# A decoder layer with routed experts: additions straight to the output with an index bound, and the first stage's loads and context projections in another order

## The chip, the cores and the metric

The kernel runs on one core of a Trainium2 chip. The metric is the device time of one execution in microseconds (us). Every duration below comes from one profiled execution of the kernel before or from its three timed runs.

## The reference, cut to what matters

One decoder layer over 2048 tokens of width 256, in float32, in three stages: gated linear attention with a running state, cross attention over 1601 context rows, and a feed-forward part in which each token goes to 4 of 16 experts.

```python
x = x + attn(layernorm(x), Wq, Wk, Wv, Wo, Wg1, Wg2, norm_w)      # stage 1: 16 heads, chunks of 64
x = x + xattn(layernorm(x), ctx_1024, ctx_1024, W_q, b_q, W_k, b_k, W_v, b_v, W_o, b_o)
x = x + ffn(layernorm(x), keys, w1, b1, w2, b2, rw, rb)
# ffn: logits -> top_k(4) -> softmax weights w; out = sum_k w_k * (gelu(x @ w1[e]^T + b1[e]) @ w2[e]^T + b2[e])
```

## The kernel before, in words

Each engine has an instruction list of its own, written out by hand; the only order between engines is that of semaphores. TensorE is `pe`, VectorE `dve`, ScalarE `act`, GpSimd `pool`, and SyncE (`sp`) issues nearly all transfers, one after the other.

**Stage 1.** Tokens are cut into NB = 4 blocks of 512 columns, x being held transposed (`x_t`). The opening does the norm of block 0 alone: `mean(0)` and `variance(0)` on TensorE (L603, L611), `centred(0)` and `normalised(0)` on VectorE (L438, L447), `squares(0)` and `deviations(0)` on ScalarE (L310, L314). Beside it the keys of the cross attention are projected in four quarters of 416 context rows: `context_keys(i)` (L719, eight products into two PSUM banks), copied and squared on ScalarE (L389), the squares summed by head in `key_lengths(i)` (L728), the longest taken in `longest_key(i)` (L543). Then `keys(0, f)` (L617) gives the raw keys of block 0, `key_maximum` (L452) their maximum, `exp_keys` (L334) their exponentials `ek`. SyncE copies `ek` into doubled rows `ekd` with 32 transfers a block (`doubled_keys`, L225), GpSimd multiplies them by the rotation table into `kf` (`rotated_keys`, L269), lays out values (`padded_values`) and splits a quarter of the context keys into three bfloat16 parts (`key_parts`, L284). The block loop of TensorE (L757) begins with `queries(0, 0)`, after the longest keys of all four quarters (`k_lmax`, L754); its `scores(i, 0)` (L660) needs all four parts of `kf`.

SyncE issues the loads in this order: the whole of `const` (six tables; the first, `mean_w`, is what the norm needs), the first block of `x_t`, `a_wk`, the whole of `ctx_t`, `x_wk`, `x_bk`, six weights, `rope`, the rest of `x_t`, five more weights (L238 to L248).

**Stage 2** is the cross attention, four blocks of 52 steps. Beside it, for each finished block, the residual rows are written by GpSimd to a DRAM tensor `y_rows` (L1365), the normed rows to `xn_rows` (L1372), and the tokens are sorted by expert into slots of 128. `y_rows` and `xn_rows` have 128 rows more than there are tokens; slots that hold no token point to those. They are filled with zeros by SyncE (L1302, L1303).

**Stage 3** runs over TILES = 79 tiles of 128 slots, whatever the routing; the slots of all experts are packed, so tiles without tokens stand last. For each tile GpSimd gathers rows (`gather`, L1382), TensorE turns them and multiplies by `w1` and `w2` (L1861, L1869), VectorE adds a bias and scales (L1697, L1699), and GpSimd adds the tile to `y_rows` by an indirect transfer that accumulates (`add`, L1391). Each addition waits until the one before has landed (`s_add`, L1395); VectorE waits for the landing of the addition one tile back (L1700). After the last one SyncE copies `y_rows` to the output (L1354 to L1356).

Of the kernel before, what the change touches and what calls it, by code (L numbers as in the profile page):

```python
# [7 lines left out]
ALU = mybir.AluOpType  # L8
# [7 lines left out]
P = 128  # L16
N = 2048
# [59 lines left out]
def decoder_layer(nc, d):  # L77


    with ExitStack() as ctx:  # L80
# [3 lines left out]
        def sem(name):  # L84
            return ctx.enter_context(nc.semaphore(name))
# [20 lines left out]
        ld_x0, ld_x, ld_const, ld_rope, ld_aw, ld_xw, ld_ctx, out_done = (sem(s) for s in (  # L106
            "ld_x0", "ld_x", "ld_const", "ld_rope", "ld_aw", "ld_xw", "ld_ctx", "out_done"))
# [45 lines left out]
        with ExitStack() as st, nc.Block() as block:  # L153
# [51 lines left out]
            s_wos = sema("wos")  # L205
# [30 lines left out]
            @block.sync  # L236
            def _(sp):
                sp.dma_start(const[:, :, :], d["const"]).then_inc(ld_const, 16)  # L238
                sp.dma_start(x_t[:, :, 0:BLK], d["x_t"][:, :, 0:BLK]).then_inc(ld_x0, 16)
                sp.dma_start(a_wk[:], d["a_wk"]).then_inc(ld_wk, 16)  # L240
                for dst, name in ((ctx_t, "ctx_t"), (x_wk, "x_wk"), (x_bk, "x_bk")):
                    sp.dma_start(dst[:], d[name]).then_inc(ld_ctx, 16)
                for dst, name in ((a_wv, "a_wv"), (a_wg1, "a_wg1"), (a_wq, "a_wq"), (a_wg2, "a_wg2"), (a_wo, "a_wo"), (a_nw, "a_nw")):
                    sp.dma_start(dst[:], d[name]).then_inc(ld_aw, 16)
                sp.dma_start(rope[:, :], d["rope"]).then_inc(ld_rope, 16)
                sp.dma_start(x_t[:, :, BLK:N], d["x_t"][:, :, BLK:N]).then_inc(ld_x, 16)
# [3 lines left out]
                sp.wait_ge(k_neg, 1)  # L250
                sp.dma_start(n_dram.rearrange("(p n) -> p n", p=P), minus[:]).then_inc(k_out, 16)
                for i in range(NB):
                    sp.wait_ge(kp1, i + 1)
                    sp.wait_ge(kp2, i + 1)
                    for n in range(3):
                        sp.dma_start(k_dram[n].rearrange("(t p) n -> p t n", p=P)[:, :, i * KPART:(i + 1) * KPART],
                                     kp[:, n]).then_inc(k_out, 16)
                    if i + 1 < NB:
                        doubled_keys(sp, i + 1)
                sp.wait_ge(k_out, 16 + 16 * 3 * NB)  # L260
                sp.dma_start(k_first[SHIFT:SHIFT + 1], n_dram[0:4 * KEYS].rearrange("(o h n) -> o h n", o=1, h=4)).then_inc(k_row[0], 16)
                for r in range(NPR):
                    sp.wait_ge(k_row[0], 16 * (r + 1))
                    sp.dma_start(k_first[r * HD:(r + 1) * HD],
                                 k_dram[K_PART[r]].rearrange("(h j) n -> j h n", j=HD)[:, 0:4, 0:KEYS]).then_inc(k_row[0], 16)

            @block.gpsimd
            def _(pool):
# [28 lines left out]
                pool.memset(v_hd[:], 0.0).then_inc(set_up, 1)  # L297
                pool.memset(minus[:], -1.0).then_inc(k_neg, 1)
                pool.wait_ge(set_up, 6)
                pool.wait_ge(ld_rope, 16)  # L300
# [8 lines left out]
            def _(act):  # L309
# [127 lines left out]
            def _(dve):  # L437
# [108 lines left out]

                dve.memset(eps_ln[:], LN_EPS).then_inc(set_up, 1)
                dve.memset(eps_rms[:], RMS_EPS).then_inc(set_up, 1)
                dve.memset(ones[:], 1.0).then_inc(set_up, 1)
                dve.memset(ngm[:], 0.0).then_inc(set_up, 1)  # L550
                dve.memset(zz[:, :, BLK - 1:BLK], 1.0).then_inc(set_up, 1)
                dve.wait_ge(set_up, 6)
                dve.memset(st8[:], 0.0).then_inc(s_wos, 1)
                dve.memset(v_pl[:, :, D:D + 64], 0.0).then_inc(s_wos, 1)
                dve.wait_ge(ld_const, 16)
                dve.wait_ge(ld_x0, 16)
                centred(0)
                normalised(0)
                dve.wait_ge(ld_aw, 16 * 6)
# [3 lines left out]
                key_maximum(0, 0)  # L563
                longest_key(0)
                key_maximum(0, 1)
                longest_key(1)
                longest_key(2)
                longest_key(3)
                dve.wait_ge(ld_rope, 16)
                dve.wait_ge(ld_x, 16)  # L570
# [31 lines left out]
            def _(pe):  # L602
# [153 lines left out]
                pe.wait_ge(ld_x, 16)  # L756
# [81 lines left out]
        y_rows = nc.dram_tensor("y_rows", (N + P, D), F32, kind="Internal").ap()  # L838
# [3 lines left out]
        with ExitStack() as st:  # L842
# [413 lines left out]
            nc.clear_and_free_semaphores(a_sems)  # L1256
            s_xout, s_scat, s_etile = (sem("r_" + n) for n in ("xout", "scat", "etile"))
# [32 lines left out]
            def _(sp):  # L1290
# [12 lines left out]
                sp.dma_start(y_rows[N:N + P], x2r[:, 1]).then_inc(s_zout, 16)  # L1303
# [51 lines left out]
                sp.dma_start(d["out"].rearrange("o n c -> (o n) c"), y_rows[0:N]).then_inc(out_done, 16)  # L1355
                sp.wait_ge(out_done, 16)  # L1356

            @block.gpsimd
            def _(pool):
# [18 lines left out]
                pool.wait_ge(s_zout, 32)  # L1378
# [106 lines left out]
            def _(dve):  # L1485
# [36 lines left out]
                def residual_rows(j):  # L1522
                    dve.wait_ge(s_zout, 32)
# [432 lines left out]
```

## Time and profile before

| what | value |
|---|---|
| three timed runs | 1305.41, 1306.72, 1309.56 us; median 1306.72 |
| the profiled execution | 1309.25 us, of which 1307.5 us are its span, from the first to the last instruction |
| stage 1, stage 2, stage 3 | roughly to 200 us, to 710 us, to the end |
| TensorE busy | 94% of the span |
| TensorE in the first 20 us | 17.43 of 20 us, at the lower rate for much of it |
| from the last TensorE product to the end | some 15 us |

A profile row gives start and duration in us, the engine, the line of the kernel, the operation, what is written and read, and how many instructions are merged. In brackets stands how long the engine was idle before, and what ended that. SPq rows are transfers being issued; what is moved lands later.

### The profile page before, as it was taken

The numbers are of one execution on the slowest core, as the hardware profiler recorded it, in microseconds if no ns is written. First come the engines' busy times: TensorE is split into PE (matmuls) and PEld (weight loads), VectorE is DVE, ScalarE is ACT, GpSimd is POOL, SyncE is SP. The second block draws the span as 40 slices with busy tenths as digits, with TensorE's granted clock in tenths as the row PEclk, the third lists the DMA queues.
The fourth block names the chain that finished last, engine by engine and source line by source line (L and its number), as shares of the span: only waits on it lengthen the run. The fifth ranks groups of instructions, "written<-read, shape, count | busy, mean of one in ns | idle before, by whom it ended". The sixth has DMA issues, their size and how long they took to land.

```text
span 1307.5 us, 29863 instructions
## 1 busy us (share of the span) xinstructions
PE 1231.3 (94%) x10812; PEld 827.8 (63%) x10812; DVE 418.1 (32%) x840; ACT 669.5 (51%) x1218; POOL 373.5 (29%) x402
## 2 busy tenths in 40 slices
PE   6899999999999999999972999999999999999995
PEld 2456556433333333333331999999999999999994
DVE  2688776831133224323531111111111111111110
ACT  3432442599989989989950333333333333333331
POOL 1332330000002221030165334333333333333331
PEclk9899989999999999999985999999999999999998
DMA  6111111840001001000052746557225621526223
GB/s 239 41 34 49 36 48 38 188 107 14 22 19 46 14 22 36 29 14 18 18 210 98 260 131 200 177 154 242 55 32 136 194 40 32 169 64 201 32 36 81
DMA packets 51125, 116.85 MB, mean 89 GB/s; under 512 B 11522, under 2 KB 34642, under 8 KB 43714
## 3 DMA queue, kind: packets, MB, share of 16 engines
q1 hardware_dynamic: 32676, 90.73, 21.3%
q0 software_dynamic: 18368, 24.98, 10.1%
q8 instruction: 58, 0.95, 0.3%
q14 instruction: 23, 0.19, 0.0%
HBM read 203.98 MB, written 23.07 MB: 174 GB/s over the span
## 4 chain that ended last, share of the span: by engine, by line
PE 73%; ACT 2%; issue 2%; DVE 2%; POOL 1%; DMA 1%; POOLq 0%; DVEq 0%; ACTq 0%
PE psum L1861 22%; PE psum L1869 21%; PE psum L1745 14%; PE psum L1734 12%; ACT pr L1446 2%; PE psum L1852 1%; POOL slot_rows L1376 1%; PE psum L1759 1%; PE psum L1095 0%; PE psum L1882 0%; PE psum L1788 0%; PE psum L1779 0%; DMA y_rows<-q_room,idx 0%; PE psum L1059 0%; PE psum L1074 0%
## 5 line engine op out<-in xcount | busy, mean ns | idle before, releaser
L1474 ACT ACTIVATE q_room<-psum,arena 128x128 f32<-128x128 f32 x632 | 180.2, 368 | 423.3 <-PE psum L1861 423.3
L1446 ACT ACTIVATE pr<-psum 128x1024 f32<-128x1024 f32 (+1 forms) x416 | 383.1, 1077 | 24.6 <-PE psum L1734 24.5
L1861 PEld LDWEIGHTS psum<-q_room,arena 128*128 128x128 f32 x2528 | 294.6, 192 | 5.6 <-issue 0.9
L1861 PE MATMUL psum<-q_room,arena 128*128 128x128 f32 x2528 | 295.2, 275 | 1.2 <-DVE q_room L1690 1.2
L1869 PE MATMUL psum<-arena,q_room 128*128 128x256 f32 x1264 | 285.8, 380 | 0.0
L1869 PEld LDWEIGHTS psum<-arena,q_room 128*128 128x128 f32 x1264 | 234.4, 190 | 28.3
L1745 PE MATMUL psum<-pr,v_pad 128*32 128x512 f32 (+1 forms) x1664 | 222.2, 602 | 2.4 <-ACT pr L1446 1.8
L1396 POOL DMA_INDIRECT y_rows<-q_room,idx x79 | 125.5, 1589 | 302.1 <-DVE q_room L1699 258.5
L1734 PE MATMUL psum<-q_room,arena 97*32 97x512 bf16 (+1 forms) x2448 | 165.0, 379 | 0.0
L1734 PEld LDWEIGHTS psum<-q_room,arena 97*32 97x32 bf16 (+1 forms) x2448 | 72.4, 96 | 119.9 <-issue 88.3
L1697 DVE TENSOR_TENSOR yb<-psum,arena 128x256 f32<-128x256 f32 x79 | 33.6, 425 | 251.9 <-PE psum L1869 251.9
L1690 DVE COPY q_room<-psum 128x256 f32<-128x256 f32 x79 | 33.6, 425 | 242.2 <-PE psum L1852 242.2
L1388 POOL DMA_INDIRECT q_room<-xn_rows,idx x79 | 79.8, 1011 | 60.4 <-POOL idx L1384 58.9
L1376 POOL DMA_INDIRECT slot_rows<-entry,slot_i x64 | 62.7, 980 | 107.5 <-DVE slot_i L1609 89.2
L1745 PEld LDWEIGHTS psum<-pr,v_pad 128*32 128x32 f32 (+1 forms) x1664 | 36.1, 108 | 79.5 <-ACT pr L1446 75.1
L1488 DVE COPY arena<-psum 128x512 f32<-128x512 f32 x16 | 11.1, 692 | 199.7 <-PE psum L1745 199.7
L1365 POOL DMA_DIRECT2D y_rows<-ctx_t x4 | 3.5, 866 | 249.6 <-DVE ctx_t L1531 244.8
L1384 POOL COPY idx<-slots 128x1 uint32 x79 | 58.1, 735 | 4.9 <-issue 4.9
L272 POOL TENSOR_TENSOR kf<-ekd,rope 128x512 f32<-128x512 f32 x16 | 21.9, 1368 | 127.0 <-DMA ekd<-ek 127.0
L1734 PE MATMUL psum<-q_room,kk_room 97*32 97x512 bf16 (+1 forms) x816 | 54.6, 379 | 0.9 <-DVE v_pad L1012 0.6
L1734 PEld LDWEIGHTS psum<-q_room,kk_room 97*32 97x32 bf16 (+1 forms) x816 | 23.3, 96 | 43.1 <-issue 30.7
L1495 DVE RECIPROCAL arena<-arena 128x512 f32<-128x512 f32 x15 | 50.3, 3353 | 0.5
(228 smaller groups left out, 976.5 us busy)
## 6 DMA issues: line engine op xcount, KB each, us to landing
arena<-in_f_w_dram SPq DMA_DIRECT2D x81, 1028.0 KB
arena<-in_f_w_dram SPq DMA_DIRECT2D x81, 1024.0 KB
q_room<-q_parts SPq DMA_DIRECT2D x96, 64.0 KB
ekd<-ek SPq DMA_DIRECT2D x128, 32.0 KB, 2.0
arena<-k_parts SPq DMA_DIRECT2D x18, 200.1 KB, 7.1
q_parts<-arena SPq DMA_DIRECT2D x12, 256.0 KB, 4.9
k_parts<-kp SPq DMA_DIRECT2D x12, 208.0 KB, 2.3
y_rows<-ctx_t POOLq DMA_DIRECT2D x4, 512.0 KB, 3.5
```

The lines of the kernel that those rows point to most:

```text
L1376: pool.indirect_dma_start(out=slot_rows, out_offset=bass.IndirectOffsetOnAxis(ap=slot_i[:, c, k:k + 1].bitcast(U32), axis=0), in_=entry[:, ...
L1384: pool.tensor_copy(idx[:, a:a + 1], slots[:, bass.ds(at, 1)].bitcast(U32)).then_inc(s_idx, 1)
L1388: pool.indirect_dma_start(out=xg[:, a % 4], out_offset=None, in_=xn_rows, in_offset=bass.IndirectOffsetOnAxis(ap=idx[:, a:a + 1], axis=0)) ...
L1396: pool.indirect_dma_start(out=y_rows, out_offset=bass.IndirectOffsetOnAxis(ap=idx[:, a:a + 1], axis=0), in_=yt[:, a % 2], in_offset=None, ...
L1446: act.activation(pr[0:rows, step % 3, 2 * e:2 * e + 2, :], psum[0:rows, b:b + 2, :], ACT.Exp).then_inc(s_ex, 1)
L1474: act.activation(hid[:, a, f, :], psum[:, 2 * a + b, (f % 4) * P:(f % 4 + 1) * P], ACT.Gelu, bias=w1[:, a, KD * F + f:KD * F + f + 1]).the ...
L1495: dve.reciprocal(rden, rden).then_inc(s_rd, 1)
L1690: dve.tensor_copy(xgt[:, a], psum[:, 6 + a, 0:D].rearrange("p (k t) -> p k t", k=KD)).then_inc(s_xgt, 1)
L1734: mm = pe.matmul(psum[r:r + part, 2 * (p % 3) + j, :], key_rows(h)[0:SHIFT + 1, kt * P + r:kt * P + r + part], q_op[0:SHIFT + 1, h, :], st ...
L1745: mm = pe.matmul(psum[32 * j:32 * j + 32, 6, :], v_pad[0:rows, kt, 4 * g + j, :], pr[0:rows, (GR * i + n) % 3, j, :], start=kt == 0, stop= ...
L1861: mm = pe.matmul(psum[:, 2 * a + b, (f % 4) * P:(f % 4 + 1) * P], w1[:, a, k * F + f * P:k * F + (f + 1) * P], xgt[:, a, k, :], start=k == ...
L1869: mm = pe.matmul(psum[:, 4 + a, 0:D], hid[:, a, f, :], w2[:, a, f, :], start=f == 0, stop=f == FF - 1)
```

## The change

- The output tensor itself takes the place of `y_rows`: residual rows and additions go to it. It has no spare rows, so the additions carry an index bound (`bounds_check=N - 1`, and an index beyond it is no error). The zero fill of the spare rows, its wait, and the copy at the end are gone.
- The loads are issued in another order, with `ctx_t` in two pieces (the first quarter, and the rest) and `const` in two (the first table, and five).
- On TensorE five products of ones come first, then `context_keys(0)`, then the norm; `context_keys(2)` and `(3)` and the `key_lengths` are moved too. ScalarE and VectorE follow the same order; `a_wos` is computed later. The engines no longer wait for the GpSimd fill of `v_hd` at the start.

```diff
             def _(sp):
-                sp.dma_start(const[:, :, :], d["const"]).then_inc(ld_const, 16)
+                sp.dma_start(x_wk[:], d["x_wk"]).then_inc(ld_ctx, 16)
+                context(0, slice(0, KPART))
+                sp.dma_start(const[:, 0:1, :], d["const"][:, 0:1, :]).then_inc(ld_x0, 16)
                 sp.dma_start(x_t[:, :, 0:BLK], d["x_t"][:, :, 0:BLK]).then_inc(ld_x0, 16)
+                sp.dma_start(x_bk[:], d["x_bk"]).then_inc(ld_ctx, 16)
+                context(1, slice(KPART, KEYP))
+                sp.dma_start(const[:, 1:6, :], d["const"][:, 1:6, :]).then_inc(ld_const, 16)
                 sp.dma_start(a_wk[:], d["a_wk"]).then_inc(ld_wk, 16)
-                for dst, name in ((ctx_t, "ctx_t"), (x_wk, "x_wk"), (x_bk, "x_bk")):
-                    sp.dma_start(dst[:], d[name]).then_inc(ld_ctx, 16)
...
                 act.preload_act_table_set("natural_log_exp_and_others")
-                act.wait_ge(set_up, 6)
+                act.wait_ge(set_up, 5)
+                act.wait_ge(ld_ctx, 16 * 2)
+                context_keys(0)
                 squares(0)
+                context_keys(1)
                 deviations(0)
-                act.wait_ge(ld_ctx, 16 * 3)
-                context_keys(0)
+                context_keys(2)
                 exp_keys(0, 0)
-                context_keys(1)
                 exp_keys(0, 1)
-                for i in range(2, NB):
-                    context_keys(i)
+                context_keys(3)
...
                 centred(0)
+                longest_key(0)
                 normalised(0)
+                longest_key(1)
+                key_maximum(0, 0)
+                key_maximum(0, 1)
+                longest_key(2)
                 dve.wait_ge(ld_aw, 16 * 6)
...
                 def context_keys(i):
+                    pe.wait_ge(ld_cq[min(i, 1)], 16)
...
+                pe.wait_ge(set_up, 1)
+                for _ in range(5):
+                    pe.matmul(psum[:, 7, :], ones[:, 0:P], ones[:], start=True, stop=True)
+                pe.wait_ge(ld_ctx, 16 * 2)
+                context_keys(0)
+                pe.wait_ge(ld_x0, 16 * 2)
+                mean(0)
                 pe.wait_ge(ld_const, 16)
-                pe.wait_ge(ld_x0, 16)
-                mean(0)
+                key_lengths(0)
+                context_keys(1)
                 variance(0)
-                pe.wait_ge(ld_ctx, 16 * 3)
-                context_keys(0)
+                key_lengths(1)
+                context_keys(2)
                 pe.wait_ge(ld_wk, 16)
-                pe.wait_ge(set_up, 6)
+                pe.wait_ge(set_up, 5)
                 pe.wait_ge(s_xn, 1)
                 keys(0, 0)
-                key_lengths(0)
-                context_keys(1)
                 keys(0, 1)
-                key_lengths(1)
-                for i in range(2, NB):
-                    context_keys(i)
-                    key_lengths(i)
+                key_lengths(2)
+                context_keys(3)
+                key_lengths(3)
...
-        y_rows = nc.dram_tensor("y_rows", (N + P, D), F32, kind="Internal").ap()
+        y_rows = d["out"].rearrange("o n c -> (o n) c")
...
-                sp.dma_start(y_rows[N:N + P], x2r[:, 1]).then_inc(s_zout, 16)
...
                 sp.wait_ge(s_add, 16 * TILES)
-                sp.dma_start(d["out"].rearrange("o n c -> (o n) c"), y_rows[0:N]).then_inc(out_done, 16)
-                sp.wait_ge(out_done, 16)
...
                     pool.indirect_dma_start(out=y_rows, out_offset=bass.IndirectOffsetOnAxis(ap=idx[:, a:a + 1], axis=0),
-                                            in_=yt[:, a % 2], in_offset=None, compute_op=ALU.add).then_inc(s_add, 16)
+                                            in_=yt[:, a % 2], in_offset=None, bounds_check=N - 1, oob_is_err=False, compute_op=ALU.add).then_inc(s_add, 16)
```

## Rows read from the trace of the kernel before

**Rows 1.** The page: busy time of each engine over the span.

```profile
PE 1231.3 (94%) x10812; PEld 827.8 (63%) x10812; DVE 418.1 (32%) x840; ACT 669.5 (51%) x1218; POOL 373.5 (29%) x402
```

**Rows 2.** The timeline of the last 18 us: start, duration, what ran.

```profile
1289.74 2.32 PE L1869 MATMUL psum<-arena,q_room 128*128 128x256 f32 x10
...
1292.81 0.35 DVE L1699 TENSOR_SCALAR q_room<-yb,slots 128x256 f32<-128x256 f32 x1 [0.16 <-DVE yb L1697]
1294.91 1.55 POOL L1396 DMA_INDIRECT y_rows<-q_room,idx  x1 [2.92 <-DMA y_rows<-q_room,idx]
1298.73 0.62 SPq L1355 DMA_DIRECT2D out_dram<-y_rows  x1
```

**Rows 3.** The table of transfers: issued by, count, size each, median us from issue to landing.

```profile
out_dram<-y_rows SPq DMA_DIRECT2D x1, 8.4
...
q_room<-xn_rows,idx POOLq DMA_INDIRECT x79, 2.8
y_rows<-q_room,idx POOLq DMA_INDIRECT x79, 3.8
```

**Rows 4.** The additions (L1396) and gathers (L1388): durations on GpSimd, min/median/max ns.

```profile
L1396 POOL DMA_INDIRECT y_rows<-q_room,idx x79: 1549/1587/1637, 732.9 to 1294.9; - x79
...
L1388 POOL DMA_INDIRECT q_room<-xn_rows,idx x79: 967/1012/1023, 713.6 to 1265.2; - x79
```

**Rows 5.** The chain of waits: the first products of two tiles, one after the other.

```profile
1274.34 3.57 PE psum L1861 x32
...
1281.58 3.57 PE psum L1861 x32
```

**Rows 6.** The first loads: issue on the timeline, then sizes and landing in the table of transfers.

```profile
1.99 0.57 SPq L240 DMA_DIRECT2D a_wk<-in_a_wk_dram  x1
2.60 0.43 SPq L242 DMA_DIRECT2D ctx_t<-in_ctx_t_dram  x1
...
3.55 0.65 SPq L242 DMA_DIRECT2D x_bk<-in_x_bk_dram  x1
...
ctx_t<-in_ctx_t_dram SPq DMA_DIRECT2D x1, 1664.0 KB, 8.8
...
a_wk<-in_a_wk_dram SPq DMA_DIRECT2D x1, 256.0 KB, 5.5
...
x_bk<-in_x_bk_dram SPq DMA_DIRECT2D x1, 1.0 KB, 8.7
```

**Rows 7.** TensorE's opening on the timeline.

```profile
6.93 3.70 PE L608 MATMUL psum<-x_t,const 128*128 128x512 f32 x4 [6.93 <-DMA x_t<-in_x_t_dram]
...
13.20 3.16 PE L614 MATMUL psum<-sq,const 128*128 128x512 f32 x4 [2.57 <-ACT sq L312]
```

**Rows 8.** From the fourth context quarter to the block loop.

```profile
32.75 3.06 PE L724 MATMUL psum<-ctx_t,x_wk 128*128 128x416 f32 x8
...
37.01 0.89 PE L733 MATMUL psum<-xn,const 128*32 128x416 f32 x4 [1.20 <-ACT xn L396]
...
38.63 3.67 PE L624 MATMUL psum<-xa,a_wq 128*128 128x512 f32 x8 [0.73 <-issue]
```

**Rows 9.** The first keys, their doubling, the last rotated part, and the first scores of block 0.

```profile
19.51 1.88 PE L619 MATMUL psum<-xa,a_wk 128*128 128x512 f32 x4
...
22.67 0.69 ACT L340 ACTIVATE ek<-psum,ngm 128x512 f32<-128x512 f32 x1 [1.85 <-DVE ngm L460]
...
23.39 20.70 SPq L233 DMA_DIRECT2D ekd<-ek  x32
...
45.53 1.27 POOL L272 TENSOR_TENSOR kf<-ekd,rope 128x512 f32<-128x512 f32 x1 [3.37 <-DMA ekd<-ek]
...
57.38 0.50 PE L674 MATMUL psum<-qc,kf 32*128 32x128 f32 x6
...
65.85 22.70 SPq L233 DMA_DIRECT2D ekd<-ek  x32
```

**Rows 10.** A stretch of 1 us: length, PE busy (instructions), granted clock, DMA share, GB/s.

```profile
14.00:15.00 1.00, 1.00 (x2) 0.50 1.00 418
```

More of the change, by code:

```diff
@@ L104, in decoder_layer @@
         xn = sb("xn", [P, KD, BLK])
-        ld_x0, ld_x, ld_const, ld_rope, ld_aw, ld_xw, ld_ctx, out_done = (sem(s) for s in (
-            "ld_x0", "ld_x", "ld_const", "ld_rope", "ld_aw", "ld_xw", "ld_ctx", "out_done"))
+        ld_x0, ld_const, ld_rope, ld_aw, ld_xw, ld_ctx = (sem(s) for s in (
+            "ld_x0", "ld_const", "ld_rope", "ld_aw", "ld_xw", "ld_ctx"))
         set_up = sem("set_up")
@@ L197, in decoder_layer @@
             minus = sba("minus", [P, BLK // 2], BF16)
-            s_wos = sema("wos")
+            s_wos = sema("wos"); ld_cq = [sema("ld_cq_%d" % i) for i in range(2)]
             s_mean = sema("mean"); s_cent = sema("cent"); s_sq = sema("sq"); s_var = sema("var")
@@ L237, in _, with context @@
             def _(sp):
-                sp.dma_start(const[:, :, :], d["const"]).then_inc(ld_const, 16)
+                def context(i, own):
+                    sp.dma_start(ctx_t[:, :, own], d["ctx_t"][:, :, own]).then_inc(ld_cq[i], 16)
+                sp.dma_start(x_wk[:], d["x_wk"]).then_inc(ld_ctx, 16)
+                context(0, slice(0, KPART))
+                sp.dma_start(const[:, 0:1, :], d["const"][:, 0:1, :]).then_inc(ld_x0, 16)
                 sp.dma_start(x_t[:, :, 0:BLK], d["x_t"][:, :, 0:BLK]).then_inc(ld_x0, 16)
+                sp.dma_start(x_bk[:], d["x_bk"]).then_inc(ld_ctx, 16)
+                context(1, slice(KPART, KEYP))
+                sp.dma_start(const[:, 1:6, :], d["const"][:, 1:6, :]).then_inc(ld_const, 16)
                 sp.dma_start(a_wk[:], d["a_wk"]).then_inc(ld_wk, 16)
-                for dst, name in ((ctx_t, "ctx_t"), (x_wk, "x_wk"), (x_bk, "x_bk")):
-                    sp.dma_start(dst[:], d[name]).then_inc(ld_ctx, 16)
                 for dst, name in ((a_wv, "a_wv"), (a_wg1, "a_wg1"), (a_wq, "a_wq"), (a_wg2, "a_wg2"), (a_wo, "a_wo"), (a_nw, "a_nw")):
@@ L245, in _ @@
                 sp.dma_start(rope[:, :], d["rope"]).then_inc(ld_rope, 16)
[L246 removed]
+                sp.dma_start(x_t[:, :, BLK:N], d["x_t"][:, :, BLK:N]).then_inc(ld_rope, 16)
                 for dst, name in ((x_wv, "x_wv"), (x_wo, "x_wo"), (x_wq, "x_wq"), (x_bq, "x_bq"), (x_bo, "x_bo")):
@@ L249, in _ @@
                 doubled_keys(sp, 0)
-                sp.wait_ge(k_neg, 1)
+                sp.wait_ge(k_neg, 2)
                 sp.dma_start(n_dram.rearrange("(p n) -> p n", p=P), minus[:]).then_inc(k_out, 16)
@@ L295, in key_parts @@
                     pool.tensor_tensor(kp[:, 2], own, kp[:, 1], ALU.subtract).then_inc(kp2, 1)
-                pool.memset(v_hd[:], 0.0).then_inc(set_up, 1)
+                pool.memset(v_hd[:], 0.0).then_inc(k_neg, 1)
                 pool.memset(minus[:], -1.0).then_inc(k_neg, 1)
-                pool.wait_ge(set_up, 6)
-                pool.wait_ge(ld_rope, 16)
+                pool.wait_ge(k_neg, 2)
+                pool.wait_ge(ld_rope, 16 * 2)
                 rotated_keys(0)
@@ L545, in longest_key @@
                     dve.tensor_reduce(k_len4[:, i:i + 1], psum[0:HR, 0, 0:KPART], AX_X, ALU.max).then_inc(k_lmax, 1)
+                dve.memset(ones[:], 1.0).then_inc(set_up, 1)
                 dve.memset(eps_ln[:], LN_EPS).then_inc(set_up, 1)
                 dve.memset(eps_rms[:], RMS_EPS).then_inc(set_up, 1)
-                dve.memset(ones[:], 1.0).then_inc(set_up, 1)
                 dve.memset(ngm[:], 0.0).then_inc(set_up, 1)
                 dve.memset(zz[:, :, BLK - 1:BLK], 1.0).then_inc(set_up, 1)
-                dve.wait_ge(set_up, 6)
+                dve.wait_ge(set_up, 5)
                 dve.memset(st8[:], 0.0).then_inc(s_wos, 1)
                 dve.memset(v_pl[:, :, D:D + 64], 0.0).then_inc(s_wos, 1)
-                dve.wait_ge(ld_const, 16)
-                dve.wait_ge(ld_x0, 16)
+                dve.wait_ge(ld_x0, 16 * 2)
                 centred(0)
+                longest_key(0)
                 normalised(0)
+                longest_key(1)
+                key_maximum(0, 0)
+                key_maximum(0, 1)
+                longest_key(2)
                 dve.wait_ge(ld_aw, 16 * 6)
@@ L562, in _ @@
                 dve.wait_ge(s_wos, 2 + KD)
[L563 to L567, printed above, removed]
                 longest_key(3)
-                dve.wait_ge(ld_rope, 16)
-                dve.wait_ge(ld_x, 16)
+                dve.wait_ge(ld_const, 16)
+                dve.wait_ge(ld_rope, 16 * 2)
                 for i in range(NB):
@@ L755, in _ @@
                 pe.wait_ge(s_wos, 2 + KD)
-                pe.wait_ge(ld_x, 16)
+                pe.wait_ge(ld_rope, 16 * 2)
                 for i in range(NB):
@@ L1256, in decoder_layer @@
             nc.clear_and_free_semaphores(a_sems)
+            out_done = sem("out_done")
             s_xout, s_scat, s_etile = (sem("r_" + n) for n in ("xout", "scat", "etile"))
@@ L1377, in _ @@
                                                     in_=entry[:, c, k, :], in_offset=None).then_inc(s_scat, 16)
-                pool.wait_ge(s_zout, 32)
+                pool.wait_ge(s_zout, 16)
                 pool.wait_ge(s_yout, 16 * NB)
@@ L1522, in residual_rows @@
                 def residual_rows(j):
-                    dve.wait_ge(s_zout, 32)
+                    dve.wait_ge(s_zout, 16)
                     if j > 0:
```

## The prediction

> **What bounds the kernel now.** I read the page first. TensorE is busy 94% of the span and no other engine above 51% [rows 1], so most of the time is its products, and the change takes none of these away; it adds five. What it can save is time in which TensorE waits, at the two ends of the program. So the timeline of the two ends was read next, then the table of transfers for the loads and for the last copy, and last the granted clock in short stretches.
>
> At the end TensorE is done at 1289.74 + 2.32 = 1292.06, VectorE has the last tile at 1293.16, the last addition is issued at 1294.91, because the one before had not landed, and the copy to the output is issued at 1298.73, when the last addition has landed [rows 2]. It lands 8.4 us later [rows 3], at 1307.1; the span ends at 1307.5. Nothing else runs beside it.
>
> At the start TensorE waits 6.93 us for the first block of x and then works at about half rate: four products take 3.70 us in the mean and 3.16 us in the variance, against 1.88 us for four products of the same form at 19.51 [rows 7, 9]. At 14 us the granted clock is 0.50 [rows 10], the lower of its two levels (1.2 GHz against 2.4). Then it alternates with ScalarE over the context quarters, and the block loop starts at 38.63 [rows 8].
>
> **The end: the copy.** It is removed with all it waited for. Its 8.4 us [rows 3] lie wholly on the path, since no engine works then. SyncE still waits for the last addition, and the 0.4 us from landing to the end stay. Term: -8.4. The four writes of residual rows stay the same size with another address.
>
> **The end: the additions.** 79 tiles of 128 slots are 10112 slots for 2048 x 4 = 8192 tokens; the 1920 or more that are empty wrote zeros to the spare rows, and now fall beyond the bound. Tiles that are wholly empty stand last. The trace has no bounded transfer. Two additions lie on the path at the end, the last but one (until 1294.91) and the last (3.8 us from issue to landing). Below, the nearest row is a gather of the same size that doesn't accumulate, 2.8 us to landing [rows 3]: 1.0 less each, -2.0. Above, the check might cost GpSimd as much again as an accumulating transfer takes over a gather, 1.587 - 1.012 = 0.6 us [rows 4]: +1.2. I take -1.0, nearer to the gather, because the last tiles have nothing to move. Elsewhere additions are covered: a tile takes 1281.58 - 1274.34 = 7.24 us [rows 5], an addition 3.8 us.
>
> **The removed fill and wait** (128 rows of zeros in stage 2) stand beside 500 us in which TensorE and ScalarE alternate: nothing.
>
> **The start: when the context can begin.** `context_keys(0)` waits for `x_wk` and for `x_bk`, and `x_bk` is issued only behind the first block of x. So the context quarter is not early with respect to the data: ahead of `x_bk` stand 256 + 416 + 64 + 512 = 1248 KB. Before, 1152 KB had landed with `a_wk` at 1.99 + 5.5 = 7.5 us, and 2816 KB with `ctx_t` at 2.60 + 8.8 = 11.4, so 427 KB a us; 96 KB more make 7.7. `x_bk` landed at 3.55 + 8.7 = 12.25, that is 0.25 us after the 256 KB that stood between it and `ctx_t` should have landed (11.4 + 0.6) [rows 6]. The same again gives a first context product at 8.0 us, call it T. The norm, which started at 6.93, now starts behind eight products. The other tables reach 2816 KB at 11.4 to 11.6 and `a_wk` some 0.6 later, both ahead of their use.
>
> **The start: the chain from there.** In the new order TensorE has no gap until the fourth quarter: each wait for ScalarE or VectorE has products in front of it. From T: context 3.06, mean 1.88, lengths 0.89, context 3.06, variance 1.88, lengths 0.89, context 3.06 (sum 14.7), both keys 3.76, lengths 0.89 (19.4), then the fourth quarter, from whose first product to the loop it was 38.63 - 32.75 = 5.88 [rows 8, 9]. The loop starts at T + 25.2 = 33.2, 5.4 us earlier. The norm's own chain (subtract, square, variance, root, multiply) needs the variance at T + 8.9 and the normed block at T + 14.7; between lie two ScalarE steps and a VectorE step, some 3.5 us, so keys don't wait.
>
> **The start: the clock.** The sum holds at full clock. The first context quarter and the mean are 4.9 us of products at full rate and double at the lower level. The five new products begin at about 1.4 us, when the ones are set, and last until 6 at the rate of rows 7 (0.93 each); then TensorE idles 2 us. Before, a burst of 3.70 us followed by 2.57 us of idleness left the next products slow [rows 7, 10]. So it could be full clock all through (0) or slow for both (+4.9). I take +1.5, as if the first 3 us of work (half of what they then need) ran at the lower level; nearer to the full clock than to the slow end, because TensorE now has work without a gap from T on. Term for the start: -5.4 + 1.5 = -3.9, bounds -5.4 and -0.5.
>
> **What is late next.** The doubling of keys. The first `ek` comes at T + 14.7 + (22.67 - 19.51) = T + 17.9, that is 25.9 where it was 22.67: later, though the loop is earlier. 0.7 for it, 20.7 of issue on SyncE, 1.4 to land and 1.27 on GpSimd [rows 9] put the last `kf` at T + 42.0. The scores want it 57.38 - 38.63 = 18.75 after the loop's start, at T + 43.95. It had 10.6 us to spare and has 2.0. The second block's 32 transfers took 22.70 us to issue [rows 9]; at that pace nothing is to spare and nothing lost. GpSimd's split of context keys, behind it, ends some 3 us later than before, and its transfers stand on SyncE in front of the second block's doubling, which has over 10 us to spare. I price this at nothing, up to +2.
>
> **The sum** is -8.4 - 1.0 - 3.9 = -13.3. Against the profiled execution, 1309.25 us (a span of 1307.5 and 1.75 around it), it gives 1295.9; that run is 2.5 above the median of 1306.72. Against the median: 1293.4.
>
> **A rule of the Trainium skill** bears on T. In the trace small transfers wait behind large ones: 1 KB took 8.7 us [rows 6]. The Trainium skill, DMA: Bandwidth & Descriptors, section "Queues, rings and completion order", says that completion is not first in, first out for each issuing engine. Taken at its strongest, `x_bk` would overtake the 512 KB of x; the first rival below has what that would do here, and the row above speaks against it.
>
> **Rivals.**
>
> *The bias overtakes x.* For: it is 1 KB. Against: 8.7 us before. Without the 512 + 64 KB T is 576 / 427 = 1.3 us earlier, and the gap behind the five products shrinks to 0.7 us, so the clock term goes: -5.4 - 1.3 = -6.7 for the start, 1290.6 in all. Chance 0.10.
>
> *The start gives nothing.* The clock falls before T, the first products run slow (+4.9), and the key doubling then takes the rest. For: rows 7. Start 0: 1306.72 - 9.4 = 1297.3. Chance 0.22.
>
> *The copy's time stays.* The change doesn't do what it says: additions into the output tensor, or the bound, cost at the end what the copy did. For: no row shows a bounded addition. Against: the copy had to read and write 2 MB, an addition moves 128 rows. Start -3.9 only: 1302.8. Chance 0.03.
>
> *The bound slows every tile.* VectorE ends a tile's result by waiting for the addition of the tile before. VectorE has a tile 1.1 us after its second products end [rows 2], and with some 0.8 us until the addition is issued and 3.8 until it lands that is 5.7 us; VectorE comes to the wait at 7.24 + 1.1 = 8.3. So 2.6 us are to spare, and GpSimd's own order (addition after landing) has about as much. From an addition of 3.8 + 2.6 = 6.4 us on, each further us costs 79 us. If the bound doubled the landing to 7.6, it would be 1.2 x 79 = +95, against -13: about 1388, slower. Against: a check of 128 indices is small beside what GpSimd does for them in 1.6 us [rows 4]. Chance 0.03.
>
> **How the numbers follow.** My forecast, 1293.4, has 0.62. The unknowns around it: start -5.4 to -0.5, additions -2.0 to +1.2, doubling 0 to +2, and the median itself, whose three runs spread over 4 us. That is 1289 to 1299.5, and it takes in the first two rivals. 0.3% is 3.9 us, about what a measurement of this kernel can tell from no change. The copy alone is worth twice that. Faster 0.95; same 0.02 (half of the copy's rival and a little more); slower 0.03.
>
> **What would show it.** In the changed profile: no transfer after the last addition, and an end within 0.5 us of its landing; landings of additions near 3.8 us, those of the last tiles shorter. First context product at 8.0 and the block loop at 33 to 35; `x_bk` landing with the first block of x, not before; the first `ek` later than 22.67; the last `kf` of block 0 within 2 us of the first scores. The prediction is wrong if additions take over 6 us, if the loop starts after 38, or if the scores of block 0 wait for GpSimd.

## The result and the profile after

| | median (lowest to highest) | the kernel before, on the same chip | ratio, 95% interval |
|---|---|---|---|
| changed kernel | 1290.87 us (1288.94 to 1294.63), 4 runs | 1307.09 us (1305.41 to 1309.56), 4 runs | 0.9878 (0.985 to 0.9906) |
| changed kernel, run again later | 1292.08 us (1289.36 to 1293.96), 4 runs | 1304.88 us (1302.16 to 1309.91), 7 runs | 0.9897 (0.9862 to 0.9932) |

The change gains 16.2 us in the first comparison and 12.8 in the second; I had forecast 13.3. The profiled executions have spans of 1307.5 and 1288.5 us, 19.0 apart. That is more than either median shows, so a part of it needs an explanation of its own. (The table of the kernel before says that TensorE is busy 17.43 of the first 20 us; the trace has 10.50, so more was idle there than that table lets one think.)

**The end.** The timeline of the last 10 us of the changed kernel:

```profile
1274.24 7.07 PE L1877 MATMUL psum<-arena,q_room 128*128 128x256 f32 x32
...
1279.79 1.55 POOL L1404 DMA_INDIRECT out_dram<-q_room,idx  x1 [5.48 <-DVE q_room L1707]
...
1283.45 1.55 POOL L1404 DMA_INDIRECT out_dram<-q_room,idx  x1 [2.11 <-DMA out_dram<-q_room,idx]
```

TensorE ends at 1274.24 + 7.07 = 1281.31, and the span 7.2 us later, where it was 15.4 [rows 2]. There is no copy. The last but one addition lands 2.80 us after its issue (in the chain of waits below), where it had been 3.71. First the kernel before, then the changed one:

```profile
1290.44 3.71 DMA y_rows<-q_room,idx
...
1279.79 2.80 DMA out_dram<-q_room,idx
```

The table of transfers over these last microseconds gives the likely reason. In the kernel before, the last two additions move 0.26 MB; in the changed one they move 0.00 MB, in packets under 512 B alone. Again before, then changed:

```profile
q0 software_dynamic: 288, 0.26, 12.7%
...
DMA packets 289, 0.02 MB, mean 2 GB/s; under 512 B 288, under 2 KB 288, under 8 KB 288
## 3 DMA queue, kind: packets, MB, share of 16 engines
q0 software_dynamic: 288, 0.00, 1.5%
```

GpSimd itself works as long as before on a bounded addition, 1.55 to 1.64 us:

```profile
L1404 POOL DMA_INDIRECT out_dram<-q_room,idx x79: 1549/1587/1637, 722.2 to 1283.5; - x79
```

One thing at the end is new. SyncE's waits (what its queue waited for, us in total, times, longest), in the changed kernel:

```profile
SPq L852 <- DMA out_dram<-q_room,idx: 15.0, 1, 15.0
...
SPq L852 <- PEq L852: 2.1, 1, 2.1
```

and in the kernel before:

```profile
SPq L842 <- DMA out_dram<-y_rows: 7.7, 1, 7.7
SPq L842 <- PEq L842: 0.2, 1, 0.2
```

After the last landing SyncE now waits 2.1 us for another engine (the row names TensorE's queue) at the end of the stage's block, where it waited 0.2. It is 2.1 us in all seven profiles without a copy and 0.2 us in all three with one, so the copy had covered 1.9 us of it; what the wait consists of, no row shows. So the end is -8.4 (copy), -0.9 and -0.9 or 1.0 (two additions), +1.9 = -8.3, and the stretch itself measures -8.25.

**The start.** The opening of the changed kernel on the timeline, down to the first scores of block 0:

```profile
1.49 6.89 PE L744 MATMUL psum<-ones 128*128 128x512 f32 x10 [1.49 <-DVE zz L557]
...
8.70 3.06 PE L730 MATMUL psum<-ctx_t,x_wk 128*128 128x416 f32 x8 [0.32 <-DMA x_bk<-in_x_bk_dram]
...
11.60 1.88 PE L613 MATMUL psum<-x_t,const 128*128 128x512 f32 x4
...
25.75 0.69 ACT L346 ACTIVATE ek<-psum,ngm 128x512 f32<-128x512 f32 x1 [1.78 <-DVE ngm L466]
...
26.46 21.41 SPq L233 DMA_DIRECT2D ekd<-ek  x32
...
32.97 5.37 PE L629 MATMUL psum<-xa,a_wq 128*128 128x512 f32 x8 [0.81 <-issue]
...
49.29 1.77 POOL L278 TENSOR_TENSOR kf<-ekd,rope 128x512 f32<-128x512 f32 x1 [3.78 <-DMA ekd<-ek]
...
53.42 0.50 PE L679 MATMUL psum<-qc,kf 32*128 32x128 f32 x6
```

The first context product starts at 8.70 and waited for `x_bk`, as said; the table of transfers has 5.5 us from issue to landing for it. These products run at the full rate (3.06 and 1.88 us). The rate has to be read from their durations: the granted clock of a stretch reads 1.00 in the kernel before too while its first four products take 3.70 us. The transfer's row, then that stretch of the kernel before:

```profile
x_bk<-in_x_bk_dram SPq DMA_DIRECT2D x1, 1.0 KB, 5.5
...
8.00:9.00 1.00, 1.00 (x3) 1.00 1.00 426
```

The block loop starts at 32.97, which is 5.66 us earlier than in [rows 8].

**The rest.** TensorE's last product comes 10.75 us earlier, the loop start only 5.66. Nearly all of the other 5.1 us is in stage 1: the first product of stage 2 starts at 226.13 before and at 215.62 in the changed kernel, 10.5 us earlier. The stretches of stage 1 tell where (length, PE busy, granted clock, DMA share, GB/s); first the kernel before:

```profile
35.00:80.00 45.00, 39.38 (x363) 0.92 0.16 41
80.00:125.00 45.00, 43.02 (x413) 0.96 0.15 40
125.00:170.00 45.00, 43.03 (x420) 0.96 0.15 39
170.00:215.00 45.00, 42.83 (x406) 0.92 0.20 52
```

then the changed kernel:

```profile
35.00:80.00 45.00, 41.31 (x393) 0.94 0.19 50
80.00:125.00 45.00, 43.02 (x405) 1.00 0.16 42
125.00:170.00 45.00, 43.02 (x407) 1.00 0.16 41
170.00:215.00 45.00, 42.82 (x390) 0.96 0.16 43
```

A mean of 0.96 over 45 us is one spell of some 3.4 us at 0.50. The kernel before has six in the block loop (two, one, one and two in the rows above), the changed kernel three. Of these, its row from 35 to 80 us shows one and a part of another, which begins at 33 us. The eight products behind the attention of block 0 show what one costs: in the kernel before they fall into such a spell, in the changed kernel they don't. First before (line 657 in stretches of 1 us, and the timeline of TensorE), then after:

```profile
100.00:101.00 1.00, 1.00 (x3) 0.48 (x2) 0.50 0.00 0
...
99.02 5.40 PE L657 MATMUL psum<-og,a_wos 128*128 128x512 f32 x8
```

```profile
94.00:95.00 1.00, 1.00 (x4) 0.48 (x3) 1.00 0.00 0
...
93.50 3.70 PE L662 MATMUL psum<-og,a_wos 128*128 128x512 f32 x8
```

That is 1.7 us. Three fewer spells are 5.1 us, and 5.66 + 5.1 = 10.76 against the 10.75 measured. What stayed open was whether the change causes the missing spells.

### The profile page after: what moved, and what is told of

Read it like the earlier page. It is cut to its first block, busy times and chain, and to the rows that moved or that the text cites. A ratio compares the mean times of both kernels' runs of the same rounds, so it can differ in the third digit from the quotient of the medians.

```text
span 1288.5 us, 29965 instructions
## 1 busy us (share of the span) xinstructions
PE 1229.3 (95%) x10822; PEld 826.5 (64%) x10822; DVE 417.4 (32%) x840; ACT 670.0 (52%) x1218; POOL 375.9 (29%) x402
## 4 chain that ended last, share of the span: by engine, by line
PE 74%; ACT 2%; issue 2%; DVE 2%; POOL 1%; DMA 1%; POOLq 0%; DVEq 0%; ACTq 0%
PE psum L1869 22%; PE psum L1877 21%; PE psum L1753 14%; PE psum L1742 12%; ACT pr L1454 2%; PE psum L1860 1%; POOL slot_rows L1384 1%; PE psum L1767 1%; PE psum L1105 1%; PE psum L1890 0%; PE psum L1796 0%; PE psum L1787 0%; PE psum L1069 0%; PE psum L1084 0%; DMA out_dram<-q_room,idx 0%
## 5 line engine op out<-in xcount | busy, mean ns | idle before, releaser
L1404 POOL DMA_INDIRECT out_dram<-q_room,idx x79 | 125.5, 1589 | 300.3 <-DVE q_room L1707 257.5
L1396 POOL DMA_INDIRECT q_room<-xn_rows,idx x79 | 79.8, 1011 | 61.1 <-POOL idx L1392 59.6
L1373 POOL DMA_DIRECT2D out_dram<-ctx_t x4 | 3.5, 866 | 249.6 <-DVE ctx_t L1539 244.9
```

The source lines that it names most:

```text
L1396: pool.indirect_dma_start(out=xg[:, a % 4], out_offset=None, in_=xn_rows, in_offset=bass.IndirectOffsetOnAxis(ap=idx[:, a:a + 1], axis=0)) ...
```

## The experiments

**The end alone, and the start alone.** The first kernel is the one before with this, and without the zero fill of the spare rows and the waits for it:

```diff
-        y_rows = nc.dram_tensor("y_rows", (N + P, D), F32, kind="Internal").ap()
+        y_rows = d["out"].rearrange("o n c -> (o n) c")
...
-                sp.dma_start(d["out"].rearrange("o n c -> (o n) c"), y_rows[0:N]).then_inc(out_done, 16)
-                sp.wait_ge(out_done, 16)
...
-                                            in_=yt[:, a % 2], in_offset=None, compute_op=ALU.add).then_inc(s_add, 16)
+                                            in_=yt[:, a % 2], in_offset=None, bounds_check=N - 1, oob_is_err=False, compute_op=ALU.add).then_inc(s_add, 16)
```

> The kernel before with only the end changed: additions straight to the output with the index bound, no copy, no zero fill. Between the two profiles the stretch from TensorE's last product to the end of the span went from 15.4 to 7.2 us. Theory A (the end is worth 8.2 us by itself: the copy's 8.4, two additions at the end 0.9 shorter each, less some 1.9 us of the program's end that the copy had covered): 1307.1 - 8.2 = 1298.9 us, and 7.2 us after the last product. Theory B (the end is worth what I predicted, 9.4 us, and the 1.9 us are an accident of the one profile): 1297.7, and 6 us or less after the last product. The start up to the block loop stays at 38.6 us in both.

Measured: 1296.55 us (1295.45 to 1297.65) beside 1305.27 (1304.94 to 1305.57), ratio 0.9936 (0.992 to 0.9953), that is -8.7 us. The last product ends 7.12 us before the end of the span, and SyncE's wait for the other engines is there again:

```profile
SPq L842 <- PEq L842: 2.1, 1, 2.1
```

The profile is A's: 7.1 us at the end, not 6, and the 2.1 us come back in another kernel. The time lies between A (-8.2) and B (-9.4), nearer to A, and doesn't decide it. The first stage is that of the kernel before, and it shows three spells in the blocks in place of six.

The second is the reverse: the changed kernel with the end of the kernel before, the zero fill and the unbounded additions included.

```diff
-        y_rows = d["out"].rearrange("o n c -> (o n) c")
+        y_rows = nc.dram_tensor("y_rows", (N + P, D), F32, kind="Internal").ap()
...
                 sp.wait_ge(s_add, 16 * TILES)
+                sp.dma_start(d["out"].rearrange("o n c -> (o n) c"), y_rows[0:N]).then_inc(out_done, 16)
+                sp.wait_ge(out_done, 16)
```

> The changed kernel with the end of the kernel before (internal rows, zero fill, unbounded additions, copy). In the two profiles the block loop started 5.7 us earlier, but TensorE's last product 10.8 us earlier; the difference of 5.1 us is three fewer stretches in which the granted clock stood at 0.50 in the four blocks of stage 1. Theory A (where such stretches fall is a matter of the single execution, not of the change): 5.7 us on average, some 1301.4 us, and the number of low stretches in the blocks lies anywhere between 3 and 6. Theory B (the change moves TensorE's gaps so that fewer low stretches follow, always): 10.8 us, 1296.3 us. The end takes 15.4 us after the last product in both.

Measured: 1299.32 us (1297.61 to 1302.19) beside 1305.27, ratio 0.9954 (0.9936 to 0.9972), -5.95 us. The loop starts at 32.88. From the last product to the end it is 14.9 us, not the 15.4 expected: the copy takes 8.1 us from issue to landing here, and it is issued 3.53 us after the last addition in place of 3.82. Its first stage is instruction for instruction that of the changed kernel, and yet the blocks are slower:

```profile
80.00:125.00 45.00, 43.03 (x398) 0.96 0.15 41
125.00:170.00 45.00, 43.02 (x398) 0.96 0.15 39
170.00:215.00 45.00, 42.83 (x398) 0.96 0.17 46
```

Five spells in place of three. Theory A held: the number differs between executions of the same first stage. With the first stage of before it is six here and three in the kernel with the end alone; with the changed one it is three and five. So no lasting effect of the change on it shows. The two parts add up to 8.7 + 5.95 = 14.7, which lies between the two measured gains of the whole, 12.8 and 16.2; these are too far apart to say whether anything is lost between the parts.

**The products of ones.** The changed kernel without them:

```diff
-                for _ in range(5):
-                    pe.matmul(psum[:, 7, :], ones[:, 0:P], ones[:], start=True, stop=True)
```

> The changed kernel without the five products of ones ahead of the first context quarter. Theory A (they keep the clock up: in the changed kernel they run from 1.49 to 8.38 us and the first context products then take 0.35 us each): without them the first quarter and the mean run at the lower level for some 3 us and the block loop starts 1.5 to 3 us later, at 34.5 to 36; 1292.4 to 1293.9 us. Theory B (the clock at the start is a matter of chance or soon made up by later waits): the loop starts at 33.0 and the time is 1290.9. The first context product starts at 8.7 in both.

Measured: 1292.09 us (1290.89 to 1294.46) beside 1305.27, ratio 0.9905 (0.9888 to 0.9921). In the profile the first context quarter takes 5.66 us in place of 3.06, with the same loads beside it, and the loop starts at 35.54, 2.6 us later. The granted clock reads 1.00 there as well, so here too only the durations show the lower rate. First one stretch of 1 us, then the timeline:

```profile
9.00:10.00 1.00, 1.00 (x2) 1.00 1.06 439
...
8.68 5.66 PE L730 MATMUL psum<-ctx_t,x_wk 128*128 128x416 f32 x8 [8.68 <-DMA x_bk<-in_x_bk_dram]
...
14.17 1.88 PE L613 MATMUL psum<-x_t,const 128*128 128x512 f32 x4
...
35.54 1.95 PE L629 MATMUL psum<-xa,a_wq 128*128 128x512 f32 x4 [0.81 <-issue]
```

The place and size are A's. The total doesn't show it: 1292.09 against the changed kernel's 1290.87 and 1292.08 in other comparisons. The runs of one kernel spread over 4 to 5 us, and the profiled one had only two spells in the blocks. From the times alone one would have said that the products of ones do nothing.

**The context bias ahead of all.**

```diff
+                sp.dma_start(x_bk[:], d["x_bk"]).then_inc(ld_ctx, 16)
                 sp.dma_start(x_wk[:], d["x_wk"]).then_inc(ld_ctx, 16)
...
                 sp.dma_start(x_t[:, :, 0:BLK], d["x_t"][:, :, 0:BLK]).then_inc(ld_x0, 16)
-                sp.dma_start(x_bk[:], d["x_bk"]).then_inc(ld_ctx, 16)
```

> The changed kernel with the 1 KB of the context bias loaded first of all instead of behind the first block of x. Theory A (the first context product waits for that load: 8.70 us in the profile, 0.32 us after the products of ones): it can now start when these end, at 8.4 us, so the gain is 0.3 us at most, because the products of ones have become the gate. Theory B (TensorE would be free earlier: the products of ones take 4.6 us, as I priced them): the first context product starts at 6.2 us, the loop 2.5 us earlier. 1290.6 us by A, 1288.4 by B.

Measured: 1291.57 us (1290.58 to 1292.8) beside 1305.27, ratio 0.9899 (0.9882 to 0.9915): no gain over the changed kernel that these runs could tell. The first context product starts at 8.46, right behind the products of ones, as A said. But the loop starts at 34.40, 1.4 later, which neither theory had:

```profile
8.46 2.96 PE L730 MATMUL psum<-ctx_t,x_wk 128*128 128x416 f32 x8
...
14.84 0.89 PE L739 MATMUL psum<-xn,const 128*32 128x416 f32 x4 [1.71 <-DMA const<-in_const_dram]
...
34.40 2.81 PE L629 MATMUL psum<-xa,a_wq 128*128 128x512 f32 x6 [0.81 <-issue]
```

The length products wait 1.71 us for the five other tables. They take 10.5 us from issue to landing, against 8.3 in the changed kernel. The profiles that keep the order of the changed kernel's loads have 8.3 to 8.4 us (the changed kernel twice, and without the products of ones), and `a_wk` has 8.3 to 8.4 there and 10.5 here; so the new order is the likelier cause, though one profile of it doesn't show that.

**The index bound alone.** The kernel before with the bound and without spare rows, writing to the internal tensor still, with the copy:

```diff
-        y_rows = nc.dram_tensor("y_rows", (N + P, D), F32, kind="Internal").ap()
+        y_rows = nc.dram_tensor("y_rows", (N, D), F32, kind="Internal").ap()
...
-                                            in_=yt[:, a % 2], in_offset=None, compute_op=ALU.add).then_inc(s_add, 16)
+                                            in_=yt[:, a % 2], in_offset=None, bounds_check=N - 1, oob_is_err=False, compute_op=ALU.add).then_inc(s_add, 16)
```

> The kernel before with the index bound on its additions and no spare rows in its internal tensor; the copy stays. It tells the bound's effect from that of the place written to. Theory A (a row out of bounds isn't moved, so the last additions are shorter: 2.8 us from issue to landing in place of 3.7): the last two additions take 2.8 us each. Theory B (the output tensor is written faster than an internal one): 3.7 us each, as before. By A 1.8 us less than the kernel before, by B the same. GpSimd's own time for an addition stays 1.59 us by both.

One run, 1302.41 us beside 1304.88 (1302.16 to 1309.91): too few for the time. The timeline decides it:

```profile
1289.15 1.55 POOL L1395 DMA_INDIRECT y_rows<-q_room,idx  x1 [1.98 <-DMA y_rows<-q_room,idx]
1291.85 0.61 SPq L1354 DMA_DIRECT2D out_dram<-y_rows  x1
```

The last but one addition lands 2.69 us after its issue, the copy is issued 2.70 us after the last one, where it was 3.82 in [rows 2], and from the last product to the end it is 13.44 us in place of 15.44. So 2.0 us of the end come from the bound, with the same destination. The kernel with the end alone has 7.12: another 6.3 for the copy, its 8.4 less the 1.9 to 2.1 us that it had covered.

**The changed kernel again.** Run beside the two that follow:

> The changed kernel once more, beside the others of this call. Theory A (the end 8.2 us and the loop start 5.7 us are lasting; the number of stretches at granted clock 0.50 in stage 1 differs from one execution to the next and costs about 1.7 us each): 13.9 us under the kernel before on average, so 1291.4 where that takes 1305.3, and the profile has 2 to 5 such stretches after the loop's start. Theory B (the changed first stage always has 3): 16 us under, and 3 such stretches.

Measured: 1292.08 us, -12.8, and four spells in the blocks; the loop starts at 33.15. A expected -13.9 and 2 to 5 spells, B -16 and always three.

**Filling TensorE's waits in stage 1.**

```diff
+                    for _ in range(3 if i == 0 else 1):
+                        pe.matmul(psum[:, 4, :], ones[:, 0:P], ones[:], start=True, stop=True)
                     variance(i + 1)
                     gate_low(i)
+                    pe.matmul(psum[:, 5, 0:D], ones[:, 0:P], ones[:, 0:D], start=True, stop=True)
...
+                pe.matmul(psum[:, 7, :], ones[:, 0:P], ones[:], start=True, stop=True)
                 key_lengths(3)
+                pe.matmul(psum[:, 7, :], ones[:, 0:P], ones[:], start=True, stop=True)
```

> The changed kernel with products of ones where TensorE waited in stage 1: three ahead of the variance in block 0, one there in the others, half a one ahead of the gate's second product, one on each side of the last length products. Theory A (short idle spells of TensorE in the block loop are what the stretches at clock 0.50 follow): none or one such stretch between the loop's start and 200 us in place of 3 or more, a gain of 1.7 us for each, less up to 1 us by which the products of ones delay a block; 3 to 6 us under the changed kernel. Theory B (the stretches have nothing to do with those spells): as many as before, and the time the same or 1 to 2 us longer.

Measured: 1288.54 us (1286.19 to 1289.79) beside 1304.88, ratio 0.987 (0.9837 to 0.9904); 3.5 us under the changed kernel on the same chip. One spell is left:

```profile
35.00:80.00 45.00, 43.61 (x408) 1.00 0.20 52
80.00:125.00 45.00, 44.51 (x411) 1.00 0.16 42
125.00:170.00 45.00, 44.52 (x406) 1.00 0.15 39
170.00:215.00 45.00, 43.98 (x392) 0.96 0.17 45
```

TensorE is busy 43.6 to 44.5 of 45 us in place of 41.3 to 43.0, and the clock stays up but for one spell. The times speak for theory A: 3.5 us at the median, with ranges that overlap by 0.4 us. The profile has three spells fewer than the four of the kernel beside it, worth 5.1 us, and its last product comes 4.0 us earlier, so the products of ones would cost some 1 us. As to the spells the evidence is thinner: the two kernels with the waits filled have one each, the eight profiles with the waits two to six. And the one that is left does not follow such a wait. In the 20 us before it, TensorE's longest wait is 0.24 us, and it ended 7 us before the clock falls:

```profile
170.73 1.98 PE L619 MATMUL psum<-sq,const 128*128 128x512 f32 x4 [0.24 <-ACT sq L318]
...
177.12 5.40 PE L662 MATMUL psum<-og,a_wos 128*128 128x512 f32 x8
```

The same holds in the kernel of the next experiment. So filling the waits makes spells rarer in these profiles, but the waits are not their whole cause, and what else sets one off stays open.

**The same with the loads mended.** The bias moved behind the first context quarter, the length table (the sixth) loaded with the first, three products of ones in place of five:

```diff
+                sp.dma_start(x_bk[:], d["x_bk"]).then_inc(ld_ctx, 16)
-                sp.dma_start(const[:, 0:1, :], d["const"][:, 0:1, :]).then_inc(ld_x0, 16)
+                sp.dma_start(const[:, 0:6:5, :], d["const"][:, 0:6:5, :]).then_inc(ld_x0, 16)
...
-                for _ in range(5):
+                for _ in range(3):
...
-                pe.wait_ge(ld_const, 16)
                 key_lengths(0)
...
                 pe.wait_ge(ld_wk, 16)
+                pe.wait_ge(ld_const, 16)
```

> The same as the filled kernel, and the loads in another order: the context bias behind the first context quarter and ahead of x, the table for the key lengths together with the first table, and three products of ones at the start in place of five. Theory A (the start hangs on the products of ones and on when the tables land: bias first alone gave nothing, since the loads began later and the lengths then waited 1.7 us for their table): the first context product at 6.5 us, the block loop at 31 us, 2 us under the filled kernel. Theory B (the mean's wait for x takes back what the earlier context gives): the loop at 32.5 to 33 us and the time of the filled kernel.

Measured: 1286.14 us (1283.81 to 1289.85) beside 1304.88, ratio 0.9857 (0.9819 to 0.9894), the fastest median here, 5.9 us under the changed kernel and 2.4 under the filled one (those two spread over each other).

```profile
6.18 3.06 PE L730 MATMUL psum<-ctx_t,x_wk 128*128 128x416 f32 x8
...
9.64 1.98 PE L613 MATMUL psum<-x_t,const 128*128 128x512 f32 x4 [0.40 <-DMA x_t<-in_x_t_dram]
...
31.48 3.60 PE L629 MATMUL psum<-xa,a_wq 128*128 128x512 f32 x8
```

The context starts at 6.18, 2.5 earlier, and the loop at 31.48, 1.6 earlier than the filled kernel's 33.06. What is missing between 2.5 and 1.6 went to waits for x (0.40) and for the other context rows (0.21) and to smaller gaps. Nearer to A.

**All profiles on one line.** If the account is right, the end of TensorE's last product is that of the kernel before, moved by the loop start and by 1.7 us for each spell fewer than six:

| kernel | loop start | spells in the blocks | last product, by the account | measured |
|---|---|---|---|---|
| before | 38.63 | 6 | 1292.06 (taken) | 1292.06 |
| end alone | 38.62 | 3 | 1286.95 | 1286.58 |
| bound alone | 39.26 | 3 | 1287.6 | 1287.16 |
| start alone | 32.88 | 5 | 1284.6 | 1284.23 |
| changed | 32.97 | 3 | 1281.3 | 1281.31 |
| changed, again | 33.15 | 4 | 1283.2 | 1282.87 |
| without ones | 35.54 | 2 | 1282.2 | 1282.21 |
| bias first | 34.40 | 2 | 1281.0 | 1281.67 |
| filled | 33.06 | 1 | 1278.0 | 1278.85 |
| loads mended, filled | 31.48 | 1 | 1276.4 | 1277.16 |

It is within 0.9 us in all. The two filled kernels lie 0.8 above it; their added products are the likely reason, not a shown one, since the kernel with the bias first lies 0.7 above it too and has none.

## Why the prediction was right, and where it wasn't

The forecast was 1293.4 us, a gain of 13.3; measured were 1290.87 and 1292.08, gains of 16.2 and 12.8. The direction, the two places and the range held. That the sum came so close is in part luck: by the profiles the end gave 1.1 us less than its term and the start 1.8 us more, so two misses left one of 0.6 (13.9 for 13.3). Term by term:

- **The copy, -8.4:** it is gone and was on the path alone. But "the 0.4 us from landing to the end stay" was wrong: that is the first step that failed. SyncE's 2.1 us at the end of the block stand there now; 1.9 of them were hidden under the copy. "No engine works then" was true, but the program's end had something else to wait for. That leaves -6.5 by this sum and -6.3 by the experiments (13.44 against 7.12 us).
- **The additions, -1.0 for both:** the mechanism (empty tiles come last and move nothing) was right, the size was half. It is 0.9 to 1.1 for each of the two, -2.0 together, the lower bound that I had drawn from the gather. The upper bound, GpSimd checking for longer, had nothing in it: 1.587 us before and after.
- **The end in all** was -9.4, and -8.3 was measured; the two misses partly cancel.
- **When the context can begin, 8.0 us:** 8.70 and, as argued, the bias waiting behind x. The 1 KB took 5.5 us. That it would overtake (the first rival) didn't happen. The rule of the Trainium skill (DMA: Bandwidth & Descriptors, "Queues, rings and completion order") is not contradicted by that, since it only withholds a promise of order; but a plan that counts on the overtaking would have failed here.
- **The chain, T + 25.2:** it took 32.97 - 8.70 = 24.3; I had summed whole groups, and they overlap by 0.1 to 0.2 us at each joint. The waits for ScalarE and VectorE were hidden, as said. One wait that I held to be covered wasn't far off: the length table landed 0.7 us before it was wanted, and 1.71 us too late with the bias in front.
- **The clock, +1.5 in (0, 4.9):** the second step that failed. I priced five products at 0.93 us each and saw TensorE idle for 2 us before the context. A product in float32 of 128 columns of weights is two instructions in the rows (x10 for five), and they took 6.89 us, to 8.38. TensorE idled 0.32 us in place of 2, and the next products ran at the full rate; the term is 0. The rows had it: L608 shows x4 for the two products of the mean. Without these products the term is 2.6 us, which the experiment shows. So the start gave 5.66 where I had 3.9, which is 0.26 beyond my bound of 5.4; the later T (+0.7) and the shorter chain (-0.9) account for the rest.
- **The doubling of keys, 0:** the first `ek` was forecast at 25.9 and came at 25.75; the last `kf` came at 51.06 against T + 42.0 = 50.7, with 2.4 us to spare before the scores, forecast 2.0. Nothing was lost, though it took 21.41 us to issue.
- **What I hadn't seen:** the spells of low clock in the blocks. The sum was made against one execution with six of them. By the table above they explain why a profile can differ by 5 us from another of the same first stage. That they are also why the two comparisons gave 16.2 and 12.8 is likely and not shown, since of each four or seven runs only one was profiled. The part that belongs to the change is 8.25 + 5.66 = 13.9 by the profiles, or 8.7 + 5.95 = 14.7 by the times of its two parts.

The upper end of the range, 1299.5, was short of what its own terms give together, 1306.72 - 8.4 + 1.2 - 0.5 + 2.0 = 1301.0; nothing came near it.

The rivals that ended slower or near no change didn't come about: in the changed kernel GpSimd waited for the landing of an addition once in 79, the last time, for 2.1 us, and the landings that its chain of waits and that of the kernels beside it have at the end take 2.7 to 2.8 us, well under the 6.4 from which it would decide. The landings of the other bounded additions, which move rows, are not in the trace.

## What to carry to other kernels

Before a last transfer is priced at its whole length, look at what else would have ended behind it: here 1.9 of the copy's 8.4 us were not saved, because another wait took their place. Count instructions in the rows, not calls in the code, when work is added to keep TensorE's clock up, and set them right up to the moment at which the real work can start. When two profiles differ by more than the places that were changed, compare the granted clock over equal stretches before looking for a cause in the schedule; and where short waits of TensorE repeat in a loop, products of ones in them can pay for themselves (3.5 us at the median here, in one comparison).

## What the runs showed of the hardware

- An indirect addition whose rows all lie beyond the bound still costs GpSimd its 1.55 us and lands 2.7 to 2.8 us after its issue, against 3.5 to 3.8 with 128 rows that it writes; only packets under 512 B are moved.
- After the last landing SyncE waits 2.1 us at the end of the block in the seven profiles without a last copy, and 0.2 us in the three with one.
- The granted clock of the rows is no measure of the rate at the start of a program: it reads 1.00 from 8 to 9 us in the kernel before and from 9 to 10 us in the one without the products of ones, while the products take twice as long as later (3.70 against 1.88 us, 5.66 against 3.06).
- Waits of TensorE of 0.7 to 2.8 us in a loop were followed, in some rounds and not in others, by spells of some 3.4 us at granted clock 0.50 (1.2 GHz), each worth 1.7 us. Two executions of the changed kernel had three and four of them. With the waits filled one was left, with no wait over 0.24 us in the 7 us before it. The Trainium skill, TensorE: Matmul & The Clock Gate, section "HAM oscillation — how this bites in real kernels", describes such oscillation for waits on transfers of 3 to 5 us; here the waits are shorter and on ScalarE, and the trace agrees with it as to the two levels alone.
- In the changed kernel's runs the time follows the mean granted clock: the first four were 1288.94 at 0.982, 1290.3 at 0.981, 1291.44 at 0.979 and 1294.63 at 0.977. In the kernel before it does so only roughly: 1303.5 and 1307.68 us were both at 0.976.
